# The last layer taken token tile by token tile among the last output products, and the first loads cut to 256 KB

## The chip, the cores and the metric

The kernel runs on one NeuronCore of a Trainium2 chip. The metric is the device time of one execution in microseconds (us), the median over the runs. TensorE (PE) does the matrix products, VectorE (DVE), ScalarE (ACT) and GpSimd (POOL) the element work, and the SyncE queue (SP) issues nearly all transfers. The engines run side by side and wait for one another by semaphores.

## What is computed

Two token batches of 256 rows (512 tokens, width 512) pass through four residual layers: a product with a context quantised to 8 bits, a feed-forward layer with one chosen unit in each block of 32, a cross attention with 32 query heads and 8 key and value heads, and a layer of 8 low-rank experts of which each token takes one. The last two matter here:

```python
x = x + _L1_xattn_ref(_layernorm(x), ctx_4096, Wq, bq, Wkv, bkv, Wo, bo)   # ends with  o @ Wo + bo
x = x + _L1_ffn_ref(_layernorm(x), route_w, A, Bw)

# _L1_ffn_ref:
logits = jnp.einsum('bsd,ed->bse', x, route_w)
topk_v, topk_idx = jax.lax.top_k(logits, 1)
route_weight = jax.nn.one_hot(topk_idx[..., 0], E) * topk_v
h = jnp.einsum('bsd,erd->bser', x, A)
out = jnp.einsum('bser,eor->bso', route_weight[..., None] * h, Bw)

# _layernorm(x):  (x - mean) / sqrt(var + eps)
```

The chosen expert's output is a product of two terms that are both linear in the normalised row: the top logit and `h`.

## The kernel before

**Exact products from two halves.** A float32 operand is split into a rounded part (`_hi`) and the rest (`_lo`), and a product is the three matmuls of `mm3` (lines 323 to 325): hi·hi, hi·lo, lo·hi. ScalarE writes the `_hi` half out of a PSUM bank, VectorE subtracts it from the bank to get the `_lo` half. So most operands pass TensorE (product or transpose), ScalarE, VectorE, and then TensorE again. The order on each engine is written out by hand, and there are eight PSUM banks.

**The opening.** SP loads two context tiles in one transfer of 512 KB, four pieces of the value weights `wv_raw` of 256 KB, two more context tiles, `x`, the last four context tiles, and the key weights. TensorE turns a context tile (four 128x128 transposes, L523, in bank 2 or 3), ScalarE and VectorE write `ctxT_hi` and `ctxT_lo`, and `project("v", 0, i)` makes the values of tile i (12 matmuls) in bank 0 or 1. TensorE turns tiles 0 and 1 first and then tile i+1 ahead of values i. VectorE spreads and reads the four scalars before it makes `wv_lo`. After the eight value products come `c1`, the keys of the first head groups (`project("k", g, b)`), and four jobs `("c2", 0)` to `("c2", 3)` that turn `c2_rep` (L536). All of these small jobs (`SETUP`) use bank 2 and 3 in turn, so each waits until VectorE has read what stood there two jobs earlier (`c_stack`, L1365, for the `c2` jobs; `c1T_lo`, L1359, for the first of them).

**The end of the attention.** Head group 7 is the last. When its scores are done, TensorE turns the last probability tiles 14 and 15 (L784; they wait for POOL's `normalise`, L468), makes the values of quads 2 and 3 (`values`, 12 matmuls a quad), and the output products `output(g, t)` of the four token tiles (12 matmuls each, out of the heads' results `o` and `wo`). `last_weights` (L838, L839, L843) turns the last layer's weights for later use and stands between output products 1 and 2. Its four pieces share bank 2 and 3, so the third waits for ScalarE's first copy `raT` (L1281). On ScalarE that copy stands behind `root(3)` (L976) and `o_high(3)`; the root waits for VectorE's variance of token tiles 0 and 1, which exists only after output product 1.

**The last layer.** VectorE adds the output product to `x` (L1607), takes mean and variance (L1314, L1316), and normalises two tiles at once with ScalarE's square root between (L1322 to L1334). After the last output product, TensorE turns the normalised tiles (L937, 8 transposes for two tiles), ScalarE copies them (L1290), TensorE multiplies them by the router's and the experts' weights (L944), VectorE picks the expert and gates (L1708 to L1718), TensorE turns the gated rows (L950), ScalarE copies (L1293), TensorE makes the output (L956), VectorE adds it (L1724) and SP stores it, all by batches of two token tiles.

## Time and profile before

| | us |
|---|---|
| time, median of 3 runs (lowest, highest) | 646.96 (644.9, 647.04) |
| time of the profiled execution | 646.21 |
| its span in the trace | 644.3 |
| busy TensorE | 624.2 (97%) |
| busy VectorE, ScalarE, POOL | 417.6, 339.7, 294.1 |
| share of TensorE in the chain that ended last | 89% |

The span runs from the first recorded instruction to the last landing; 1.91 us of the profiled execution's time lie around it. A busy share says how long an engine had an instruction in it; TensorE's matmuls overlap (each is recorded from its start to the modelled end of its output), so the distance between two starts is the price of one, and the recorded duration is longer.
### The profile page before, as it was taken

Reading aid. Unit: us, or ns where it says so; the run is one execution under the profiler, and the core shown is the slowest. Engines: PE = TensorE matmul, PEld = TensorE weight load, DVE = VectorE, ACT = ScalarE, POOL = GpSimd, SP = SyncE. Lnnn points to the kernel's source line nnn. Section 1 sums busy time; section 2 is a strip of 40 time slices with the busy share of each in tenths; the row PEclk is TensorE's granted clock in tenths of the full one; section 3 lists DMA queues with packets and bytes.
Section 4 is the critical chain, followed back from the end, with each engine's and each line's share of the span. In section 5 each row is a group of like instructions: output and inputs, shape, how many; then the busy total and the mean of one; then the engine's idle time right before and its main releaser. Section 6 shows DMA issues by size and latency. Waiting matters only on the chain.

```text
span 644.3 us, 9758 instructions
## 1 busy us (share of the span) xinstructions
PE 624.2 (97%) x3116; PEld 513.6 (80%) x3116; DVE 417.6 (65%) x928; ACT 339.7 (53%) x701; POOL 294.1 (46%) x260
## 2 busy tenths in 40 slices
PE   5989999999999999999999999999999999999987
PEld 4767788888888878888888888888888888888764
DVE  5884607687665586487388478468459558648735
ACT  3465423333333487467467458458458558537611
POOL 2440102211216278467467378378377476535500
PEclk9999999999999999999999999999999999999979
DMA  9303002423110120120120211102012022004001
GB/s 318 107 1 131 1 0 66 131 65 98 65 33 2 65 67 1 66 65 1 65 66 0 65 30 35 65 0 65 24 41 65 0 65 65 0 0 99 1 0 67
DMA packets 22221, 33.84 MB, mean 53 GB/s; under 512 B 5825, under 2 KB 6001, under 8 KB 22201
## 3 DMA queue, kind: packets, MB, share of 16 engines
q1 hardware_dynamic: 22192, 33.59, 16.3%
q8 instruction: 11, 0.18, 0.1%
q14 instruction: 10, 0.07, 0.0%
q10 hardware_dynamic: 8, 0.00, 0.0%
HBM read 32.53 MB, written 1.05 MB: 52 GB/s over the span
## 4 chain that ended last, share of the span: by engine, by line
PE 89%; DVE 6%; ACT 3%; POOL 1%; issue 1%; DMA 1%; POOLq 0%; DVEq 0%; ACTq 0%
PE bank L323 26%; PE bank L325 25%; PE bank L324 25%; PE bank L784 8%; PE bank L597 1%; PE bank L608 1%; ACT prob L1181 1%; PE bank L956 1%; DMA ctx_raw<-in_ctx_dram 1%; PE bank L552 1%; PE bank L619 1%; DVE ctxT_lo L1344 0%; DVE neg_max L1577 0%; DVE xn L1334 0%; DVE xn L1371 0%
## 5 line engine op out<-in xcount | busy, mean ns | idle before, releaser
L468 POOL TENSOR_TENSOR prob<-prob,exp_inv 128x512 f32<-128x512 f32 x128 | 132.8, 1041 | 77.3 <-DVE exp_inv L1584 77.3
L1181 ACT ACTIVATE prob<-bank,neg_bias 128x512 f32<-128x512 f32 x128 | 88.5, 691 | 59.4 <-DVE neg_bias L1579 59.0
L1589 DVE TENSOR_TENSOR probT_lo<-bank,probT_hi 128x512 fp32r<-128x512 f32 x128 | 87.3, 687 | 23.6 <-ACT probT_hi L1190 23.6
L1577 DVE TENSOR_REDUCE neg_max<-bank 128x1 f32<-128x512 f32 x128 | 87.3, 682 | 0.0
L1190 ACT CAST probT_hi<-bank 128x512 fp32r<-128x512 f32 x128 | 73.6, 587 | 19.8 <-PE bank L784 18.7
L784 PE MATMUL bank<-ident,prob 128*128 128x128 f32 x512 | 67.3, 273 | 2.8 <-POOL prob L468 1.4
L784 PEld LDWEIGHTS bank<-ident,prob 128*128 128x128 f32 x512 | 59.4, 140 | 13.0 <-POOL prob L468 2.3
L1571 DVE SCALAR_TENSOR_TENSOR q_lo<-bank,bias_q,q_hi 128x512 fp32r<-128x512 f32 x32 | 24.0, 751 | 55.6 <-ACT q_hi L1166 55.6
L323 PE MATMUL bank<-k_hi,q_hi 128*128 128x512 f32 x128 | 54.1, 423 | 0.0
L448 POOL TENSOR_TENSOR w_lo<-w_raw,w_hi 128x1024 fp32r<-128x1024 f32 x7 | 16.7, 2391 | 81.5 <-ACT w_hi L1126 81.5
L1166 ACT ACTIVATE q_hi<-bank,bias_q 128x512 fp32r<-128x512 f32 x32 | 22.0, 688 | 57.3 <-PE bank L325 57.3
L323 PE MATMUL bank<-wo_hi,o_hi 128*128 128x512 f32 x128 | 51.0, 398 | 0.0
L323 PE MATMUL bank<-xT_hi,wq_hi 128*128 128x512 f32 x128 | 50.6, 395 | 0.3 <-DVE xT_lo L1487 0.3
L323 PE MATMUL bank<-probT_hi,v_hi 128*128 128x512 f32 x128 | 50.8, 397 | 0.0
L325 PE MATMUL bank<-wo_hi,o_lo 128*128 128x512 f32 x128 | 50.7, 396 | 0.0
L324 PE MATMUL bank<-wo_lo,o_hi 128*128 128x512 f32 x128 | 50.6, 396 | 0.0
L325 PE MATMUL bank<-probT_hi,v_lo 128*128 128x512 f32 x128 | 50.2, 392 | 0.0
L325 PE MATMUL bank<-k_hi,q_lo 128*128 128x512 f32 x128 | 50.2, 392 | 0.0
L324 PE MATMUL bank<-k_lo,q_hi 128*128 128x512 f32 x128 | 49.9, 390 | 0.0
L325 PE MATMUL bank<-xT_hi,wq_lo 128*128 128x512 f32 x128 | 49.9, 390 | 0.0
L324 PE MATMUL bank<-xT_lo,wq_hi 128*128 128x512 f32 x128 | 49.8, 389 | 0.0
L324 PE MATMUL bank<-probT_lo,v_hi 128*128 128x512 f32 x128 | 49.8, 389 | 0.0
(200 smaller groups left out, 1406.7 us busy)
## 6 DMA issues: line engine op xcount, KB each, us to landing
wq_raw<-in_L_xattn_Wq_dram SPq DMA_DIRECT2D x32, 256.0 KB, 3.3
wo_raw<-in_L_xattn_Wo_dram SPq DMA_DIRECT2D x32, 256.0 KB, 3.3
w_raw<-in_L_ffn_w_dram SPq DMA_DIRECT2D x7, 512.0 KB, 3.5
w_raw<-in_L_ffn_w2t_dram SPq DMA_DIRECT2D x7, 512.0 KB, 3.6
wk_raw<-in_L_xattn_Wkv_dram SPq DMA_DIRECT2D x2, 1024.0 KB, 8.9
ctx_raw<-in_ctx_dram SPq DMA_DIRECT2D x2, 512.0 KB, 5.0
wv_raw<-in_L_xattn_Wkv_dram SPq DMA_DIRECT2D x4, 256.0 KB, 5.1
x<-in_x_dram SPq DMA_DIRECT2D x2, 512.0 KB, 7.7
```

The source lines that it names most:

```text
L323: nc.tensor.matmul(dst, left(0), right(0), start=start, stop=False)
L324: nc.tensor.matmul(dst, left(0), right(1), start=False, stop=False)
L325: return nc.tensor.matmul(dst, left(1), right(0), start=False, stop=stop)
L448: nc.gpsimd.tensor_tensor(w2[1][:, :, :], w2_raw[:, :, :], w2[0][:, :, :], ALU.subtract).then_inc(w2_lo, 1)
L468: nc.gpsimd.tensor_tensor(prob[:, u % 4, :], prob[:, u % 4, :], exp_inv[:, u:u + 1].to_broadcast([P, CTX]), ALU.mult).then_inc(prob_made, 1)
L784: ins = nc.tensor.transpose(bank[2 + u % 2][:, m * P:(m + 1) * P], prob[:, u % 4, m * P:(m + 1) * P], ident[:, :])
L1166: nc.scalar.activation(q[0][:, head, :], q_bank(s, head), ACT.Identity, bias=bias_q[:, head:head + 1]).then_inc(q_hi, 1)
L1181: nc.scalar.activation(prob[:, u % 4, :], s_bank(u), ACT.Exp, bias=neg_bias[:, u:u + 1], scale=SCALE, accum_out=exp_sum[:, u:u + 1]).then_ ...
L1190: nc.scalar.copy(probT[quad % 2][0][:, :, j * P:(j + 1) * P], bank[2 + u % 2][:, :].rearrange("p (m n) -> p m n", m=MT)).then_inc(pT_hi, 1)
L1571: nc.vector.scalar_tensor_tensor(q[1][:, head, :], q_bank(s, head), bias_q[:, head:head + 1], q[0][:, head, :], ALU.add, ALU.subtract).the ...
L1577: nc.vector.tensor_reduce(neg_max[:, u:u + 1], s_bank(u), AX_X, ALU.max, negate=True).then_inc(nb_made, 1)
L1589: nc.vector.tensor_tensor(probT[quad % 2][1][:, :, j * P:(j + 1) * P], bank[2 + u % 2][:, :].rearrange("p (m n) -> p m n", m=MT), probT[qu ...
```

## The change

**Opening.** The first context transfer is cut in two of 256 KB, and the second of them is issued behind the second piece of the value weights. TensorE turns tile 0 alone, starts the values of tile 0 after it, and turns tile 1 between their first and second quarter. It then turns tiles 2 and 3, and from there on tile i+2 ahead of values i. The first eight value products use banks 0, 1, 6 and 7, the four `c2` jobs banks 4 to 7 (the quantised products, which use these later, now wait for the `c2` readers). VectorE makes `wv_lo` before it spreads the scalars, and makes the last quantised context tiles after the low keys.

**End.** The last layer's normalisation is taken apart. VectorE adds the output product and sums the row in one instruction (`tensor_tensor_reduce`), and writes `512·x - sum` in two halves of 256 columns; ScalarE squares these with an accumulated sum; and because the layer is quadratic in the normalised row, the division by the variance is one factor `inv_var` at the gating, without a square root. Everything is done for one token tile at a time. `last_weights` moves ahead of values quad 3 and needs no copy between its pieces; output product 0 is split around the transposes of probability tiles 14 and 15; and the last layer's steps stand between the output products 1, 2 and 3. The last tile's output is made, added and stored in two halves, the second half by ScalarE's queue.

```diff
-CTX_LOADS = ((0, 2), (2, 4), (4, 8))
+SETUP_BANKS = (2, 3, 2, 3, 2, 3, 2, 3, 2, 3, 4, 5, 6, 7, 2, 3, 2, 3, 2, 3)
+CTX_LOADS = ((0, 1), (1, 2), (2, 4), (4, 8))
-KV_BANKS = (0, 1) * 12 + (5, 6, 7, 4) + (0, 1, 2, 3)
+KV_BANKS = (0, 1, 6, 7) * 2 + (0, 1) * 8 + (5, 6, 7, 4) + (0, 1, 2, 3)
...
             def last_weights():
                 pe.wait_ge(ld_last, 16 * (2 + KD))
+                pe.wait_ge(pT_lo, UNITS * NKV)
                 for kk in range(KD):
-                    if kk >= 2:
-                        pe.wait_ge(raT_read, kk - 1)
...
+            def turn_tile(t):
+                for half in range(2):
+                    pe.wait_ge(xc_made, 2 * t + half + 1)
...
+            def experts(t):
...
+                for kk in range(KD):
+                    pe.wait_ge(xT3_read, 2 * t + kk // 2 + 1)
+                    ins = nc.tensor.matmul(hidden(t), xT3[:, t, kk * P:(kk + 1) * P], raT[:, kk, :],
+                                           start=(kk == 0), stop=(kk == KD - 1))
+                ins.then_inc(routed, 1)
...
+            def last_group_end(g):
+                for m in range(MT):
+                    values(g, 2, m)
+                output(g, 0, True, range(2))
+                transpose_p(g, 14)
+                transpose_p(g, 15)
+                output(g, 0, True, range(2, G))
+                last_weights()
...
-            context_high(1)
             value_weights_high(0)
+            context_high(1)
+            context_high(2)
             evacuate("v", 0, 0)
...
+            def tile_squares(t):
+                act.wait_ge(xc_made, 2 * t + 2)
...
+                nc.scalar.activation(sq_out[:, :], xn_last[:, t, :], ACT.Square, accum_out=squares[:, t:t + 1]).then_inc(sq_made, 1)
...
+            tile_squares(0)
+            o_high(NKV - 1, 3)
+            tile_copies(0)
+            tile_squares(1)
+            tile_copies(1)
+            gated_copy(0)
+            tile_copies(2)
+            tile_squares(2)
+            gated_copy(1)
+            gated_copy(2)
+            tile_copies(3)
+            tile_squares(3)
+            gated_copy(3)
...
+            def add_last_output(t):
...
+                nc.vector.tensor_tensor_reduce(out=x[:, t, :], in0=out_bank(t, True), in1=x[:, t, :], scale=1.0, scalar=0.0,
+                                               op0=ALU.add, op1=ALU.add, accum_out=tile_sum[:, t:t + 1]).then_inc(wo_added, 1)
...
+                for half in range(2):
+                    cols = slice(half * DIM // 2, (half + 1) * DIM // 2)
+                    nc.vector.tensor_scalar(xn_last[:, t, cols], x[:, t, cols], float(DIM), tile_sum[:, t:t + 1],
+                                            ALU.mult, ALU.subtract).then_inc(xc_made, 1)
...
+            add_last_output(0)
+            o_low(NKV - 1, 3)
+            add_last_output(1)
+            route(0)
+            add_last_output(2)
+            route(1)
+            route(2)
+            add_last_output(3)
+            for t in range(2):
+                last_addition(t)
+            route(3)
+            for t in (2, 3):
+                last_addition(t)
```

`route(t)` is seven instructions: top logit, first position of it (three), the factor `inv_var` out of the squares (two), and the gated rows. `last_addition(t)` adds the layer's output to `x`.

TensorE at the very start of the program. Before (`ctx_raw` are context tiles, `wv` the value weights, the waits are semaphores of transfers and of VectorE):

```order
L523 MATMUL bank2<-ident,ctx_raw_76 128x128 [waits ld_ctx0,pool_const]
L523 MATMUL bank2<-ident,ctx_raw_76 128x128 x3
L523 MATMUL bank3<-ident,ctx_raw_76 128x128 [waits ld_ctx0]
L523 MATMUL bank3<-ident,ctx_raw_76 128x128 x3
L677 MATMUL bank4<-ident,scal_rows_69 128x4 [waits scal_spread]
L323 MATMUL bank0<-wv_hi_53,ctxT_hi_51 128x512 [waits wv_lo,setup_low]
L324 MATMUL bank0<-wv_lo_54,ctxT_hi_51 128x512
```

And after:

```order
L550 MATMUL bank2<-ident,ctx_raw_76 128x128 [waits ld_ctx0,pool_const]
L550 MATMUL bank2<-ident,ctx_raw_76 128x128 x3
L346 MATMUL bank0<-wv_hi_53,ctxT_hi_51 128x512 [waits wv_lo,setup_low]
L347 MATMUL bank0<-wv_lo_54,ctxT_hi_51 128x512
L348 MATMUL bank0<-wv_hi_53,ctxT_lo_52 128x512
L550 MATMUL bank3<-ident,ctx_raw_76 128x128 [waits ld_ctx1]
L550 MATMUL bank3<-ident,ctx_raw_76 128x128 x3
L346 MATMUL bank0<-wv_hi_53,ctxT_hi_51 128x512 [waits wv_lo]
```

The turning of tile 1 and of the scalars has moved behind the first value products.

TensorE where the last layer's weights are turned, in head group 7. Before (`a_raw`, `r_raw`, `b_raw` are these weights, `wo` and `o` the operands of an output product):

```order
L325 MATMUL bank1<-wo_hi_101,o_lo_106 128x512
L838 MATMUL bank2<-ident,a_raw_109 128x128 [waits ld_last]
L839 MATMUL bank2<-ident,r_raw_110 128x8
L838 MATMUL bank3<-ident,a_raw_109 128x128
L839 MATMUL bank3<-ident,r_raw_110 128x8
L838 MATMUL bank2<-ident,a_raw_109 128x128 [waits raT_read]
L839 MATMUL bank2<-ident,r_raw_110 128x8
```

And after:

```order
L348 MATMUL bank0<-wo_hi_101,o_lo_106 128x512
L878 MATMUL bank2<-ident,a_raw_109 128x128 [waits pT_lo,ld_last]
L879 MATMUL bank2<-ident,r_raw_110 128x8
L878 MATMUL bank2<-ident,a_raw_109 128x128
L879 MATMUL bank2<-ident,r_raw_110 128x8
L878 MATMUL bank3<-ident,a_raw_109 128x128
L879 MATMUL bank3<-ident,r_raw_110 128x8
```

The wait for the copy (`raT_read`) is gone, and the block stands behind output product 0 instead of 1.

TensorE behind the first half of output product 3. Before, the whole layer followed the output products:

```order
L325 MATMUL bank7<-wo_hi_101,o_lo_106 128x512
L937 MATMUL bank0<-ident,xn_last_107 128x128 [waits raT_read,xn_made]
L937 MATMUL bank0<-ident,xn_last_107 128x128 x3
L937 MATMUL bank1<-ident,xn_last_107 128x128 [waits raT_read,xn_made]
L937 MATMUL bank1<-ident,xn_last_107 128x128 x3
L944 MATMUL bank4<-raT_115,xT3_108 128x136 [waits xT3_read,bT_read]
```

And after (`xn_last` is turned, `raT` the weights of router and experts, `bT`, `whT` the operands of the layer's output):

```order
L897 MATMUL bank2<-ident,xn_last_107 128x128 [waits xT3_read,xc_made]
L897 MATMUL bank2<-ident,xn_last_107 128x128
L911 MATMUL bank5<-raT_115,xT3_108 128x136 [waits xT3_read,o_lo]
L911 MATMUL bank5<-raT_115,xT3_108 128x136 [waits xT3_read] x3
L922 MATMUL bank0<-bT_112,whT_113 128x512 [waits whT_read]
L911 MATMUL bank4<-raT_115,xT3_108 128x136 [waits xT3_read,gated]
L911 MATMUL bank4<-raT_115,xT3_108 128x136 [waits xT3_read] x3
L346 MATMUL bank7<-wo_hi_101,o_hi_105 128x512 [waits exp_made,o_lo]
```

The turning, the experts and the output of single tiles now stand ahead of the second half of output product 3.

## Rows read from the trace of the kernel before

**Rows 1.** Waits of PE over the span: us in total, times, longest.

```profile
PE bank L838 <- ACT raT L1281: 2.4, 1, 2.4
...
PE bank L536 <- DVE c_stack L1365: 2.1, 2, 1.7
PE bank L784 <- POOL prob L468: 1.4, 2, 1.1
...
PE bank L323 <- DVE v_lo L1349: 0.4, 2, 0.2
...
PE bank L536 <- DVE c1T_lo L1359: 0.4, 1, 0.4
```

**Rows 2.** Timeline of PE, opening: start, us, instruction [idle before <-releaser].

```profile
4.36 1.94 PE L523 MATMUL bank<-ident,ctx_raw 128*128 128x128 f32 x8 [4.36 <-DMA ctx_raw<-in_ctx_dram]
...
8.58 0.77 PE L323 MATMUL bank<-wv_hi,ctxT_hi 128*128 128x512 f32 x1 [2.09 <-DVE wv_lo L1340]
...
11.28 0.45 PE L323 MATMUL bank<-wv_hi,ctxT_hi 128*128 128x512 f32 x1
...
12.72 0.60 PE L523 MATMUL bank<-ident,ctx_raw 128*128 128x128 f32 x4
...
15.93 0.60 PE L523 MATMUL bank<-ident,ctx_raw 128*128 128x128 f32 x4
```

**Rows 3.** DMA issues, opening (three short windows): size of one, us to landing.

```profile
ctx_raw<-in_ctx_dram SPq DMA_DIRECT2D x1, 512.0 KB, 3.5
...
wv_raw<-in_L_xattn_Wkv_dram SPq DMA_DIRECT2D x1, 256.0 KB, 4.4
...
ctx_raw<-in_ctx_dram SPq DMA_DIRECT2D x1, 1024.0 KB, 10.1
```

**Rows 4.** Timeline of SP, ACT and DVE, opening.

```profile
1.25 1.91 SPq L338 DMA_DIRECT2D wv_raw<-in_L_xattn_Wkv_dram  x4
...
4.82 0.50 SPq L334 DMA_DIRECT2D ctx_raw<-in_ctx_dram  x1
...
5.48 0.58 ACT L980 CAST ctxT_hi<-bank 128x512 fp32r<-128x512 f32 x1 [1.84 <-PE bank L523]
...
6.82 2.27 ACT L991 CAST wv_hi<-wv_raw 128x512 fp32r<-128x512 f32 x4
...
7.75 2.50 DVE L1340 TENSOR_TENSOR wv_lo<-wv_raw,wv_hi 128x512 fp32r<-128x512 f32 x4
...
31.93 0.67 DVE L1344 TENSOR_TENSOR ctxT_lo<-bank,ctxT_hi 128x512 fp32r<-128x512 f32 x1
```

**Rows 5.** Timeline of PE, end of the last head group and last layer.

```profile
604.86 0.66 PE L784 MATMUL bank<-ident,prob 128*128 128x128 f32 x4 [1.10 <-POOL prob L468]
...
619.14 0.48 PE L838 MATMUL bank<-ident,a_raw 128*128 128x128 f32 x1 [2.40 <-ACT raT L1281]
...
628.86 1.03 PE L937 MATMUL bank<-ident,xn_last 128*128 128x128 f32 x8
630.23 2.09 PE L944 MATMUL bank<-raT,xT 128*128 128x136 f32 x16 [0.33 <-ACT xT L1290]
...
638.46 2.74 PE L956 MATMUL bank<-bT,whT 128*128 128x512 f32 x6
```

**Rows 6.** Stretches: length, PE, PEld, DVE, ACT, POOL busy, PEclk, DMA, GB/s.

```profile
621.00:625.50 4.50, 4.50 (x13) 3.57 (x12) 0.04 (x1) 0.59 (x1) 0.00 (x0) 0.50 0.00 0
...
629.00:633.00 4.00, 3.15 (x26) 2.74 (x25) 3.32 (x11) 1.28 (x3) 0.00 (x0) 1.00 0.00 0
```

**Rows 7.** Groups by form, 603 us to the end: busy, mean ns | idle before.

```profile
L1607 DVE TENSOR_TENSOR x<-bank,x 128x512 f32<-128x512 f32 x4 | 2.8, 692 | 11.6 <-PE bank L325 11.6
```

**Rows 8.** Timeline of DVE, last layer.

```profile
636.39 0.17 DVE L1708 TENSOR_REDUCE top<-bank 128x2 f32<-128x16 f32 x1 [1.50 <-PE bank L944]
...
637.63 0.49 DVE L1718 TENSOR_TENSOR wh<-bank,r_gate 128x128 f32<-128x128 f32 x2
...
641.24 0.69 DVE L1724 TENSOR_TENSOR x<-bank,x 128x512 f32<-128x512 f32 x1 [0.17 <-PE bank L956]
```

More of the change, by code:

```diff
@@ L291, in freed_by, with last_of @@
             return (setup_low if by_vector else setup_read), count
+        def last_of(banks, n):
+            return max((m for m in range(n) if banks[m] == banks[n]), default=None)
         def kv_bank(n):
@@ L566, in project @@
                     for kk in range(KD):
+                        if kk == 1 and between is not None:
+                            between()
                         if half == 0:
@@ L812, in output_bank, with output @@
                     pe.wait_ge(o_lo, 4 * g + 4)
-            def output(g, t, last):
+            def output(g, t, last, parts=range(G)):
                 if last:
@@ L820, in output @@
                     output_bank(g, t)
-                for j in range(G):
+                for j in parts:
                     output_part(g, t, j, last)
@@ L844, in last_weights, with turn_gated, layer_output @@
                 ins.then_inc(bT_made, 1)
+            def turn_tile(t):
+                for half in range(2):
+                    pe.wait_ge(xc_made, 2 * t + half + 1)
+                    if half == 1 and t < 2:
+                        pe.wait_ge(raT_read, 2)
+                    elif half == 1:
+                        pe.wait_ge(xT3_read, 2 * (t - 2) + 2)
+                    for kk in range(2):
+                        at = (2 * half + kk) * P
+                        ins = nc.tensor.transpose(turned_half(t, half)[:, kk * P:(kk + 1) * P], xn_last[:, t, at:at + P], ident[:, :])
+                    ins.then_inc(xT3_made, 1)
+            def experts(t):
+                if t == 0:
+                    pe.wait_ge(raT_read, 2)
+                    pe.wait_ge(bT_read, 1)
+                elif t == 1:
+                    pe.wait_ge(o_lo, 4 * NKV)
+                else:
+                    pe.wait_ge(gated, t - 1)
+                for kk in range(KD):
[3 more added lines that the diff above has]
+                ins.then_inc(routed, 1)
+            def turn_gated(t):
+                pe.wait_ge(gated, t + 1)
+                nc.tensor.transpose(gated_turned(t), wh[:, t, :], ident[:, :]).then_inc(whT_made, 1)
+            def layer_output(t):
+                pe.wait_ge(whT_read, t + 1)
+                for to, cols in added_part(t):
+                    nc.tensor.matmul(to, whT[:, t * P:(t + 1) * P], bT[:, cols], start=True, stop=True).then_inc(out_made, 1)
             def pair(g, p):
@@ L1316, in tile_moments, with layer_norm @@
                 note(nc.vector.bn_aggr(moments[:, t, :], stats[:, t, :]))
-            def layer_norm(n, tiles=range(TT), between=None, meanwhile=None):
-                at = slice(tiles[0], tiles[-1] + 1)
+            def layer_norm(n, meanwhile=None):
+                at = slice(0, TT)
                 noted()
@@ L1330, in layer_norm @@
                 link(nc.vector.tensor_tensor(rstd[:, at], ln_b[:, at], ln_c[:, at], ALU.mult))
-                if between is not None:
-                    between()
-                for t in tiles:
-                    nc.vector.tensor_scalar((xn if n < 3 else xn_last)[:, t, :], x[:, t, :], moments[:, t, 0:1],
+                for t in range(TT):
+                    nc.vector.tensor_scalar(xn[:, t, :], x[:, t, :], moments[:, t, 0:1],
                                             rstd[:, t:t + 1], ALU.subtract, ALU.mult).then_inc(xn_made, 1)
@@ L1621, in pair, with last_addition @@
                 inverse(g, 2 * p)
+            def last_addition(t):
+                for part, (src, cols) in enumerate(added_part(t)):
+                    dve.wait_ge(out_made, t + part + 1)
+                    nc.vector.tensor_tensor(x[:, t, cols], src, x[:, t, cols], ALU.add).then_inc(x_final, 1)
             def group_head(g, first):
```

321 lines of the change are left out of this document (159 added, 162 removed).

## The prediction, made before the changed kernel was run

> **What bounds the kernel now.** I read the page first (TensorE busy for 97% of the span, 89% of the chain that ended last), then the waits of TensorE, then its timeline at both ends. In a kernel like this a change pays where TensorE stands still, where it runs at half clock, or where work follows the last product. The reader is to see in [rows 1, 2] that its waits add up to little and lie almost all in the first 50 us and the last 40: the first context load 4.36 us, the first product 2.09, the transposes of `c2` 2.1 and 0.4, the values 0.4, POOL's last probability tiles 1.4, and one of 2.4 for ScalarE's copy of the router's weights. The middle of the program has nearly none, and the change leaves it alone. So the result is the sum of two ends, and time gained at the first should be carried unchanged to the last.
>
> Two prices recur. A block of 4 transposes and 12 products of 512 columns takes 15.93 - 12.72 = 3.21 us; eight transposes last 1.03 with their tail, about 0.10 each, so 12 products cost 2.8, or 0.23 each [rows 2, 5]. At half clock one costs 0.43: six of them and their start-up fill 8.58 to 11.28 [rows 2].
>
> **Opening, part by part.** Before, 512 KB land 3.5 us after the issue, the eight transposes start at 4.36, and the first product at 8.58, held by VectorE's first `wv_lo` at 7.75 [rows 2 to 4]. That one stands behind both context tiles on ScalarE (`wv_hi` from 6.82) and VectorE. After:
> - Half the bytes. Between the landing of these 512 KB (about 4.3) and that of tiles 4 to 7 (4.82 + 10.1 = 14.9) the queue delivers the 3.7 MB that were issued between, 0.34 MB a us [rows 3, 4]; 256 KB less are then 0.7 us less, and tile 0 is there at 3.65. The bounds are nothing gained, if the fixed part of the 3.5 us rules, and 1.7 us, half of it.
> - Transposes 3.65, ScalarE's high half 1.1 us behind their start as before (5.48 behind 4.36), low half to 6.1, first `wv_hi` 5.3 to 5.9 (before it landed at 1.25 + 4.4 = 5.65 [rows 3, 4], and 256 KB less now stand ahead of it), first `wv_lo` 6.0 to 6.7. The first product starts at 6.7 instead of 8.6.
> - Three products at half clock to 8.0, tile 1's transposes to 8.9 (it now lands where the second piece after it did, near 6.8), then nine products. The last piece lands where it did, its high half is done by 9.1 (6.82 + 2.27) and its low half by 9.8 [rows 4], when it is not yet wanted. The clock rose 2.7 us after the start before [rows 2]. If it does so again, the values of tile 0 end at 11.3, if it rises at the same moment of the program, 12.1. I take 11.7 against 12.72: **1.0 us**, with 0.6 and 1.4 as bounds.
> - Four banks for the values take away the two waits for `v_lo`: **0.4 us** [rows 1]. What is next there is VectorE's own list. It finishes the low half of context tile 7 at 31.93 + 0.67 = 32.6 before [rows 4]; with its first tasks about 1.7 us earlier it is done at 30.9, and TensorE wants it at 30.9. That is a tie, so this gain has no reserve.
> - `c2` in banks 4 to 7 takes away 2.1 + 0.4 = **2.5 us** [rows 1], since nothing else is written there; its new wait for the low half of the last values is met a microsecond or more earlier. The second half of the context quantisation moves behind the low keys; its product is wanted more than 10 us later.
> - `x` and the other context tiles are one issue later, in a queue that is backed up anyway; tiles 4 to 7 land at 14.9 [rows 3] and are now wanted at 15.3, since TensorE turns two tiles ahead: hidden, with 0.4 us to spare.
>
> Opening: 1.0 + 0.4 + 2.5 = 3.9 us.
>
> **End, part by part.** All times are on the clock of the trace of before. TensorE is free at 603.6 and then waits for POOL until 604.86 and once more [rows 5]. Now it has quad 2's other six products and half of output product 0 to do first. It does the six to 605.0, waits some 0.2 for the low half of quad 1's results, does half of product 0 to 606.6, both transposes to 607.4, the other half to 608.8. `last_weights` now waits for the low half of tile 15, two steps of ScalarE and VectorE behind its transposes (2.0 us in all, an estimate: 0.4 of transposes, 0.3 of hop, and 0.58 and 0.69 for the two [rows 4, 7] with their hops): 609.1. So 0.5 us of waits stand where [rows 1] has 1.4.
>
> The twelve transposes of `last_weights` cost about 1.9 (0.36 for a pair of `a` and `r`), without the 2.4 us wait of [rows 5]. The wait had a second price: the clock stood at 0.50 afterwards [rows 6]. From 619.14 to 628.86 lie 9.7 us [rows 5]; half of the block (1.1) and 24 products (5.5) would be 6.6, so 3.1 us were the low clock. With no pause longer than 0.3 us here I expect 1.00 throughout.
>
> Then in order, each with its end: values of quad 3 613.8, turn tile 0 614.2, output 1 617.0, experts 0 618.0 (16 expert matmuls take 2.09 for two tiles, so 1.0 a tile [rows 5]), output 2 620.8, turn 1 and gate 0 621.3, half of output 3 622.8, turn 2 623.2, experts 1 624.2, layer output 0 625.0 (six matmuls in 2.74 for three tiles, 0.86 to 0.9 each [rows 5]), experts 2 626.0, the other half of output 3 **627.5**.
>
> Who has to be in time. VectorE per tile: the adding sum, two halves of the centring, a route. The adding sum is not in the trace. Its lower bound is the plain addition, 0.69 [rows 7], its upper bound two passes, 1.4; I take 0.8, near the plain one, as it reads the same operands, plus 0.1 for writing the sum. The halves are between 0.17 (a tiny instruction) and 0.69 (512 columns) [rows 7, 8]; I take 0.4, and 0.33 for the second behind it, in the middle. The route is seven instructions; the old six small ones take (637.63 - 636.39) = 1.24, 0.21 each [rows 8], so 6 x 0.21 + 0.3 = 1.5. Four tiles cost VectorE 4 x 3.0 = 12 us between 609 and 632, and each tile's is finished before TensorE asks for it up to tile 2 (route 0 ends at 620.3 and is wanted at 621.2; route 1 at 625.9 against 627.5; route 2 at 627.75 against 627.55, a wait of 0.2). ScalarE's half copy costs less than the 0.58 of a whole one [rows 4]; I take 0.37, and 0.8 for the square with its sum (0.58 and an estimated 0.2 for writing the sum). Together 1.8 a tile with the gated copy, less than TensorE's time per tile; they are not late.
>
> Behind 627.5 the chain of tile 3 is bare: gate 1 and 2 and layer output 1 to 629.0, VectorE's sum 627.75 to 628.5, halves to 629.3, last transposes 629.5, half copies to 630.2, experts 3 630.8, layer output 2 meanwhile, route 3 631.0 to 632.5, transpose and copy 633.1, two half outputs 634.0, two half additions 634.65. From VectorE's last addition to the end of the span it took 644.3 - 641.93 = 2.4 [rows 8]: 637.0. The half store on its own queue may give back 0.1 to 0.3, not counted. So 15.4 us from the first instruction of the layer at 628.86 [rows 5] become 9.5 from 627.5.
>
> End: 644.3 - 637.0 = 7.3 us.
>
> **Sum.** 3.9 + 7.3 = 11.2 us off the profiled execution's own 646.21: 635.0. The median of the three runs is 646.96, the lowest 644.9; the profiled one lies between, so the same sum may come out at 635.7 by the median. I forecast 635.
>
> **Rivals.**
> - *The adding sum costs two passes* (1.4 us). It stands bare once, for tile 3, and delays tile 2's route: +0.6 and up to another +0.6, 636.2. For it: an instruction with an accumulated result that the trace does not have; against: one of its operands is in PSUM, as in the 0.69 addition. The Trainium skill (Vector Engine (DVE) Microarchitecture Reference, Points that are easy to get wrong) says that the scalar-tensor-tensor form loses half its throughput with two non-bf16 sources in SBUF. Here one source is in PSUM; by that rule's letter it would not bite, and if it did the sum would be this rival's.
> - *VectorE takes over the opening.* For it: the tie at tile 7, and before the chain that ended last ran through VectorE in this stretch; POOL and VectorE also stretch each other there. Then the 1.0 and 0.4 are lost and part of the `c2` gain moves to another wait; all 3.9 lost gives 638.9.
> - *The first load comes no sooner.* 0.7 less: 635.7.
> - *The clock falls in the bare end.* Behind 629 TensorE has waits of 0.2 to 0.9 us between short bursts. If it drops there, experts 3 and layer outputs 2 and 3 (2.7 us) double: 637.7. Against: in 629 to 633 of before, with waits like the 0.33 of [rows 5], the level stayed at 1.00 [rows 6].
> - *Slower than before: the whole new tail at half clock.* Mechanism: the tail is cut into short jobs with small waits, and the level falls near 609, where the waits for quad 1 and tile 15 lie close together, and does not come back. Then 48 products cost 0.2 more each, and experts and layer outputs (7.4 us) double: +9.6 + 7.4 = 17 us, 652.0. It ends slower once about two thirds of this come true. For it: one wait of 2.4 us was followed by 6.5 us at the low level [rows 5, 6]. Against: none of the new waits is above 0.3 us before 629. The Trainium skill (TensorE: Matmul & The Clock Gate, A second HAM failure mode: psum-queue depth-cycling) tells of a kernel whose clock fell again and again from micro-idles between groups of matmuls. By that rule this rival would be likely; the row of 629 to 633, five separate short groups at 1.00, speaks against it.
>
> **How the numbers follow.** Forecast 0.50, adding sum 0.13, VectorE in the opening 0.17, first load 0.05, clock in the bare end 0.12, slower 0.03. About 0.5%, 3.2 us, is what a measurement of this kernel can tell from no change: the line is at 643.7. All cases but the last lie below it; leaving room for two of them together, faster 0.94, same 0.03, slower 0.03. The forecast's own range is 633 to 637 (opening 2.9 to 4.9, end 6.3 to 8.3); with the rivals 632.5 to 640.
>
> **What would show it.** First product near 6.7 and tile 0's values done near 11.7; no wait at the `c2` transposes, none above 0.3 at values 5 to 7; the same distance from the keys to the last group as before; no wait and no clock of 0.50 at `last_weights`; the last output product ending 9.5 us before the end of the span; the adding sum near 0.8. Wrong would be: a clock of 0.50 anywhere between the turning of the weights and the last output product, a wait at an expert or gate step above 0.5 before the last output product, or a middle that is longer by what the opening gained.

## The result, and the profile after

| | before | after |
|---|---|---|
| time, median (lowest, highest) | 645.94 (644.9, 647.04), 4 runs | 635.38 (635.3, 636.43), 4 runs |
| profiled execution, own time | 646.21 | 635.3 |
| its span | 644.3 | 633.5 |
| busy TensorE | 624.2 (97%) | 620.6 (98%) |

The ratio is 0.9842, with a 95% interval of 0.982 to 0.9863: 10.6 us less by the medians, 10.8 by the two spans. 635 was forecast, with 633 to 637 as the range.

I cut both traces at one event that each has: the eight transposes of probability tiles 12 and 13 of the last head group (601.33 before, 597.26 after). What lies ahead of it became 4.07 us shorter, what lies behind it went from 42.97 to 36.24, 6.73 us shorter. In the experiments below I call the second stretch the tail.

Waits of TensorE over the span of after (total, times, longest), against [rows 1]:

```profile
PE bank L550 <- DMA ctx_raw<-in_ctx_dram: 3.6, 1, 3.6
PE bank L346 <- DVE wv_lo L1425: 2.1, 1, 2.1
...
PE bank L917 <- DVE wh L1718: 1.3, 2, 1.0
...
PE bank L922 <- ACT whT L1330: 0.4, 1, 0.4
...
PE bank L911 <- ACT xT L1326: 0.3, 1, 0.3
PE bank L878 <- DVE probT_lo L1674: 0.3, 1, 0.3
```

The waits for `raT` (2.4), for POOL's `prob` (1.4), for `c_stack` (2.1), for `c1T_lo` (0.4) and for `v_lo` (0.4) are gone. New are only the gates (`wh`), of which the long one lies behind the last output product, and 0.3 ahead of the turning of the weights.

TensorE and ScalarE in the opening of after, start, length, instruction, idle before, against [rows 2, 4]:

```profile
3.62 1.09 PE L550 MATMUL bank<-ident,ctx_raw 128*128 128x128 f32 x4 [3.62 <-DMA ctx_raw<-in_ctx_dram]
...
6.82 0.77 PE L346 MATMUL bank<-wv_hi,ctxT_hi 128*128 128x512 f32 x1 [2.11 <-DVE wv_lo L1425]
...
8.22 1.26 ACT L1057 CAST wv_hi<-wv_raw 128x512 fp32r<-128x512 f32 x2 [0.89 <-DMA wv_raw<-in_L_xattn_Wkv_dram]
...
10.37 0.63 PE L346 MATMUL bank<-wv_hi,ctxT_hi 128*128 128x512 f32 x1
10.79 0.46 PE L347 MATMUL bank<-wv_lo,ctxT_hi 128*128 128x512 f32 x1
...
11.80 0.39 PE L348 MATMUL bank<-wv_hi,ctxT_lo 128*128 128x512 f32 x1
```

The first product comes 1.76 us sooner, and tile 0's values end (the next work of TensorE stands at 12.1) 0.6 sooner. In the opening the level of TensorE's clock has to be read from the length of its products, for the clock column says 1.00 until the level first rises, in all traces. In the kernel before, over four products of 0.63:

```profile
10.00:11.00 1.00, 1.00 (x4) 0.80 (x3) 0.90 (x6) 0.00 (x0) 0.00 (x0) 1.00 1.06 410
```

Later in the program products of 128x512 that last 0.63 go with a column of 0.50 and those of 0.39 with 1.00 (rows of `tail_only` and `root_clear` below). So I read 0.63 as the half level here too; why the column does not show it is open. The transfers are not the reason for the slow products: the DMA share is 1.04 to 1.07 on both sides of the change of length. By this reading the clock rose at 10.8, in the kernel before at 11.28.

TensorE, VectorE and ScalarE behind the last output product of after, against [rows 5, 8]:

```profile
623.27 0.39 PE L348 MATMUL bank<-wo_hi,o_lo 128*128 128x512 f32 x1
...
623.96 0.68 DVE L1698 CUSTOM_DVE_ANT_0 x<-bank,x 128x512 f32<-128x512 f32 x1
...
624.56 0.08 DVE L1698 DVE_READ_ACCUMULATOR2_ANT tile_sum<- 128x1 f32 x1
624.68 0.61 DVE L1703 TENSOR_SCALAR xn_last<-x,tile_sum 128x256 f32<-128x256 f32 x2
625.13 0.67 PE L897 MATMUL bank<-ident,xn_last 128*128 128x128 f32 x4
...
626.08 1.17 PE L911 MATMUL bank<-raT,xT 128*128 128x136 f32 x8 [0.29 <-ACT xT L1326]
...
627.29 0.17 DVE L1711 TENSOR_REDUCE top<-bank 128x1 f32<-128x8 f32 x1 [0.79 <-PE bank L911]
...
628.66 0.35 DVE L1718 SCALAR_TENSOR_TENSOR wh<-bank,inv_var,r_gate 128x128 f32<-128x128 f32 x1
...
629.07 0.33 PE L917 MATMUL bank<-ident,wh 128*128 128x128 f32 x1 [0.96 <-DVE wh L1718]
...
629.75 1.13 PE L922 MATMUL bank<-bT,whT 128*128 128x256 f32 x4 [0.35 <-ACT whT L1330]
630.49 0.86 DVE L1734 TENSOR_TENSOR x<-bank,x 128x256 f32<-128x256 f32 x2 [0.88 <-PE bank L922]
```

This is the bare chain in order: add and sum, centre, transpose, experts, route, gate, output, add; the store then ends the span at 633.5. The clock beside it, against [rows 6]:

```profile
621.00:623.00 2.00, 2.00 (x13) 1.68 (x12) 1.70 (x9) 0.00 (x0) 0.00 (x0) 1.00 0.00 0
623.00:625.50 2.50, 2.17 (x10) 1.05 (x9) 2.36 (x9) 0.53 (x2) 0.00 (x0) 1.00 0.01 3
625.50:629.00 3.50, 2.31 (x13) 1.28 (x11) 2.50 (x10) 1.27 (x4) 0.00 (x0) 1.00 0.38 146
```

### The profile page after: what moved, and what is told of

The parts are those of the page before. It is cut to its first block, busy times and chain, and to the rows that moved or that the text cites. A ratio compares the mean times of both kernels' runs of the same rounds, so it can differ in the third digit from the quotient of the medians.

```text
span 633.5 us, 9779 instructions
## 1 busy us (share of the span) xinstructions
PE 620.6 (98%) x3118; PEld 511.7 (81%) x3118; DVE 414.5 (65%) x929; ACT 340.9 (54%) x710; POOL 293.6 (46%) x260
## 4 chain that ended last, share of the span: by engine, by line
PE 95%; DVE 3%; ACT 1%; DMA 0%; issue 0%; ACTq 0%
PE bank L346 27%; PE bank L348 27%; PE bank L347 26%; PE bank L823 8%; PE bank L634 1%; PE bank L550 1%; PE bank L911 1%; PE bank L645 1%; DVE probT_lo L1674 1%; PE bank L585 1%; PE bank L656 1%; ACT prob L1247 0%; DVE neg_max L1662 0%; DMA ctx_raw<-in_ctx_dram 0%; PE bank L922 0%
```

## The experiments

Each was timed beside runs of the kernel before on the same chip. Those lay higher there than in the first comparison (medians 648.5, 648.8 and 647.1), so times are held against that median, and parts of the program against the cut named above. The kernel after was timed again only beside the last three variants; where another one is held against its 635.38 or 636.3, the difference of the medians is known to no better than about 1 us, and the traces decide. My theory: the two ends are independent and add up; the opening gains by the smaller load and the free banks, the end by the root that is gone. The rivals are in the expectations.

**Each end alone.** One part of the change's diff at a time on the kernel before. `open_only` takes the bank lists, the loads and the order of the context tiles; `tail_only` all the rest.

```
open_only
-CTX_LOADS = ((0, 2), (2, 4), (4, 8))
+CTX_LOADS = ((0, 1), (1, 2), (2, 4), (4, 8))
-KV_BANKS = (0, 1) * 12 + (5, 6, 7, 4) + (0, 1, 2, 3)
+KV_BANKS = (0, 1, 6, 7) * 2 + (0, 1) * 8 + (5, 6, 7, 4) + (0, 1, 2, 3)
+SETUP_BANKS = (2, 3, 2, 3, 2, 3, 2, 3, 2, 3, 4, 5, 6, 7, 2, 3, 2, 3, 2, 3)
...
```

> The kernel before with the opening of the change alone. Theory (the two ends add up): TensorE reaches the last head group about 4.1 us earlier than in the kernel before, the end stays as it was with its 2.4 us wait and the low clock behind it, and the time falls by 4.1 us, ratio 0.9937. Rival (the middle takes the gain back, or part of the 4.1 us seen at the last group comes from the other part of the change): less than 3 us. The chunk loop of the feed-forward layer should tell whether the 0.05 us a chunk that it lost in the changed kernel go with the opening: theory yes, 12.86 us a chunk; if it is a matter of where the program lies in memory it can be either.

> The kernel before with the end of the change alone. Theory (additive): 6.7 us less, ratio 0.9896, all in the stretch behind the transposes of probability tiles 12 and 13. Rival (the two parts need each other): under 5.5 us or over 8.

`open_only` 642.27 (639.13 to 642.37), ratio 0.9886 (0.9857 to 0.9916). `tail_only` 642.0 (639.55 to 642.54), ratio 0.9885 (0.9861 to 0.991). In the traces `open_only` reaches the cut at 597.40, 3.93 us ahead of before, with the old tail of 43.0; `tail_only` has the new tail of 36.31. So in the traces the ends add up: 3.93 + 6.66 = 10.6, against 10.8 for both.

By the medians they do not. `open_only` is 6.2 us under the kernel before and `tail_only` 6.5, together more than the change itself, and the ratio of 0.9937 expected of `open_only` lies outside its interval. Eight of the 13 runs of the kernel before that these were held against took 648.5 to 649.4 us at a mean granted clock of 0.992, and three took 645.5 to 646.2 at 0.997. The next lines suggest a reason, but no trace of such a long run of the kernel before was taken, so it is not shown.

The old opening in `tail_only` also showed something that the trace of before had not. TensorE around the `c2` transposes of `tail_only`:

```profile
46.51 0.66 PE L555 MATMUL bank<-ident,c_rep 128*128 128x128 f32 x4 [1.75 <-DVE c_stack L1430]
47.52 0.44 PE L555 MATMUL bank<-ident,c_rep 128*128 128x128 f32 x2 [0.36 <-DVE c_stack L1430]
...
48.53 0.63 PE L340 MATMUL bank<-ctxT_hi,wk_hi 128*128 128x512 f32 x1
...
49.00:50.00 1.00, 1.00 (x4) 0.81 (x3) 1.00 (x2) 0.00 (x0) 0.00 (x0) 0.50 0.00 0
...
51.09 0.63 PE L340 MATMUL bank<-ctxT_hi,wk_hi 128*128 128x512 f32 x1
```

Products of 0.63 instead of 0.39: after the wait the clock was at the half level for 3 us, which costs 1.5. In `weights_packed` below, with the same opening, it was too (products of 0.63 from 47.85 to 50.41); in the trace of before and of `root_clear` it was not. So the same wait is followed by the fall in some executions and not in others. Of the nine traces with the new opening and without this wait, eight show no fall in the opening; the ninth, `warm_variance`, has one at 8 us, behind a wait of 1.91 for the value weights.

**Only the pause removed.** The kernel before, with its weights turned into two wide bank pieces and read by two copies, so that nothing waits for `raT`.

```
weights_packed
-                        pe.wait_ge(raT_read, kk - 1)
-                    nc.tensor.transpose(bank[2 + kk % 2][:, 0:ER], a_raw[:, kk * P:(kk + 1) * P], ident[:, :])
+                    to = bank[2 + kk // 2][:, kk % 2 * (ER + EXP):(kk % 2 + 1) * (ER + EXP)]
+                    nc.tensor.transpose(to[:, 0:ER], a_raw[:, kk * P:(kk + 1) * P], ident[:, :])
...
```

> The kernel before, with one thing changed: the last layer's weights are turned in two banks of two pieces, so that TensorE does not wait for ScalarE's copy between them. Theory (most of the end's gain is this wait and the half clock behind it): no wait of 2.4 us, the granted clock stays at 1.00, output products 2 and 3 take 5.5 us instead of 7.7, and the last output product ends about 5.5 us earlier; as the layer then waits for nothing else, the time falls by 4.5 to 5.5 us, and the rest of the change (the layer by tiles among the products, the missing root) is worth only 1 to 2 us more. Rival (the interleaving is what pays): the pause moves to the start of the last layer, because the normalised tiles 0 and 1 are not ready any sooner, and the time falls by under 3 us.

646.64 (643.57 to 649.09, 10 runs), ratio 0.998 (0.9957 to 1.0003): a change of 1.3 us that cannot be told from none. The theory (4.5 to 5.5 us) fell in this form. The rival had the size right, under 3 us, but not the place: the pause moved to output product 2 and not to the start of the layer. All three engines in its trace:

```profile
621.02 0.20 ACT L977 ACTIVATE ln_b<-ln_a 128x2 f32<-128x2 f32 x1 [8.02 <-DVE ln_a L1324]
621.13 0.67 ACT L1199 ACTIVATE o_hi<-bank,bias_v 128x512 fp32r<-128x512 f32 x1
...
622.25 0.75 DVE L1602 SCALAR_TENSOR_TENSOR o_lo<-bank,bias_v,o_hi 128x512 fp32r<-128x512 f32 x1
...
623.06 0.50 PE L323 MATMUL bank<-wo_hi,o_hi 128*128 128x512 f32 x1 [2.03 <-DVE o_lo L1602]
...
625.98 0.63 PE L323 MATMUL bank<-wo_hi,o_hi 128*128 128x512 f32 x1
```

`raT` was only the first to be late. ScalarE had stood 8.02 us ahead of the root; behind it in the same queue waits the high half of the last attention result, then VectorE's low half, and output product 2 needs both. The pause (2.03) and the low clock moved there. The new theory: it is the root's place in the two queues.

**The root out of the way.** `weights_packed`, with that high half ahead of the root on ScalarE, and the low half ahead of product 1's adding on VectorE. The root and the layer over two tiles stay.

```
root_clear
+                    o_high(g, 3)
                     nc.scalar.activation(unread[:, :], rstd[:, 0:1], ACT.Sqrt)
                     root(3, slice(0, 2))
-                o_high(g, 3)
...
+                    o_low(g, 3)
                     add_output(g, 1, True)
-                    layer_norm(3, range(2), between=lambda: o_low(g, 3))
+                    layer_norm(3, range(2))
```

> The kernel before with the packed last weights (which alone moved the pause to output product 2) and with the high and low half of the last attention output (quad 3) taken ahead of the root of tiles 0 and 1 on ScalarE and ahead of product 1's adding on VectorE. Theory A (the pause under the last products is the root's place in the two queues, not the root's own time): no wait over 0.5 us of TensorE between 618 and 627, a granted clock of 1.00 there, the last product ends 4.5 us earlier than in the kernel before, and the old chain of 15.3 us stands behind it: 4 to 5 us under the kernel before on the same chip, so still 0.5 to 1.5 us over the kernel that has the new end alone. Rival B (the layer by tile is what gives the time, and a root left in its place costs elsewhere): the products end earlier, and the end is not: within 2 us of the kernel before. Rival C (the clock falls whatever the waits): the clock is at half for 3 us or more there and the gain is under 3 us.

643.53 (640.95 to 643.88), beside 648.82: ratio 0.9923 (0.99 to 0.9946), 5.3 us by the medians. Theory A holds. The stretch in which two wide pauses had stood:

```profile
618.00:624.00 6.00, 6.00 (x31) 4.99 (x30) 3.67 (x12) 1.25 (x4) 0.00 (x0) 1.00 0.00 0
```

TensorE is busy in all 6.00 us at a clock of 1.00.

**The layer behind all products.** The kernel after with output products 1 to 3 first, and its layer by tile afterwards.

```
layer_behind
+                output(g, 1, True)
+                output(g, 2, True)
+                output(g, 3, True)
                 turn_tile(0)
-                output(g, 1, True)
...
-                output(g, 3, True, range(2))
-                output(g, 3, True, range(2, G))
```

> The changed kernel with all output products ahead of the last layer on TensorE, the layer itself by token tiles and without a root as changed. Theory (interleaving hides about 5.2 us of the layer's TensorE work behind which the last tile's chain is bare): the last product ends 5.2 us earlier than in the changed kernel, and the layer behind it then takes some 14 us instead of 10; a loss of about 4 us on the changed kernel, 639.5. Rival (by tiles and without a root is enough, the order does not matter): within 1.5 us of the changed kernel. Rival on the clock: with many short waits behind the last product the granted clock falls to 0.50 and the loss is over 6 us.

639.28 (638.67 to 640.2), ratio 0.9856 (0.9837 to 0.9875), 3.0 to 3.9 us over the kernel after by the medians, 3.55 in the tail. Two rows of TensorE and the clock:

```profile
618.88 0.39 PE L348 MATMUL bank<-wo_hi,o_lo 128*128 128x512 f32 x1
...
628.34 0.33 PE L917 MATMUL bank<-ident,wh 128*128 128x128 f32 x1 [1.71 <-DVE wh L1717]
...
623.00:632.00 9.00, 6.97 (x41) 4.85 (x41) 7.05 (x27) 3.33 (x11) 0.00 (x0) 1.00 0.12 43
```

The waits are 1.38, 1.71 and 0.96 at three gates, and the clock stays at 1.00 through them. My expectation had 14 us behind the last product; it was 18.9. The loss of 4 us that I forecast came about by luck: its own parts, 5.2 us sooner and 4 us more behind, add up to a gain of 1.2. What the runs show is 5.14 sooner and 8.69 more. With these five the tail can be taken apart (from the cut to the start of the last output product, and from there to the end of the span):

| kernel | to the last product | behind it | tail |
|---|---|---|---|
| before | 27.30 | 15.67 | 42.97 |
| `weights_packed` | 25.84 | 15.67 | 41.51 |
| `root_clear` | 21.94 | 15.67 | 37.61 |
| `layer_behind` | 20.87 | 18.92 | 39.79 |
| after | 26.01 | 10.23 | 36.24 |

5.36 of the 6.73 us come without touching the layer. The other 1.37 are all the rest of the new end, and not the layer by tile alone. TensorE's waits in `root_clear`, ahead of probability tiles 14 and 15:

```profile
605.14 0.66 PE L784 MATMUL bank<-ident,prob 128*128 128x128 f32 x4 [1.12 <-POOL prob L468]
...
606.14 0.66 PE L784 MATMUL bank<-ident,prob 128*128 128x128 f32 x4 [0.34 <-POOL prob L468]
```

`layer_behind` has neither of them, since other products stand ahead of these transposes; it has one of 0.27 at the weights instead. It does the same work up to the last product in 20.87 us, `root_clear` in 21.94. So this reordering is worth 1.07. The old layer behind it would give 20.87 + 15.67 = 36.54, an estimate from the table that no run tests, and then some 0.3 us are left for going by tile among the products: it adds 5.14 us ahead of the last product and takes 5.44 off behind it. By tile and behind all products, as in `layer_behind`, it costs 3.25 us more than the old layer (18.92 for 15.67).

**The banks of `c2`.** The kernel after with setup work back in banks 2 and 3, and without the wait for the last values that the free banks needed.

```
c2_banks_back
-SETUP_BANKS = (2, 3, 2, 3, 2, 3, 2, 3, 2, 3, 4, 5, 6, 7, 2, 3, 2, 3, 2, 3)
+SETUP_BANKS = (2, 3) * 10
...
```

> The kernel after with all setup work back in two banks. Theory A (the step of 2.5 us of the prediction): waits of 1.7 and 0.35 us at the c2 transposes and 0.4 at c1 come back, and the time is 2 to 2.5 us over the kernel after: 637.4 to 637.9. Rival B: after such a wait the granted clock falls to one half for about 3 us, as in two of the three runs seen with the old opening, which adds about 1.6 us: 639 to 639.5 where it happens. Rival C: the four value banks alone have removed the waits' cause (VectorE no longer late): 635.4.

638.37 (637.93 to 639.02), ratio 0.9859 (0.9821 to 0.9898); the kernel after, run again later on, had 636.3, and 635.38 at first: 2.1 to 3.0 more. From `c1` to the first quantised tile it takes 12.56 us, the kernel after 10.26: 2.30 more. Waits of TensorE:

```profile
PE bank L554 <- DVE c_stack L1446: 1.5, 1, 1.5
...
PE bank L563 <- DVE c1T_lo L1440: 0.4, 1, 0.4
```

Theory A, 2 to 2.5 us, agrees with the 2.30 of the trace; the median lies above the 637.4 to 637.9 that it gave. The clock did not fall here.

**The first load.** The kernel after with 512 KB first.

```
big_first_load
-CTX_LOADS = ((0, 1), (1, 2), (2, 4), (4, 8))
+CTX_LOADS = ((0, 2), (2, 4), (4, 8))
...
```

> The kernel after with the first context load of 512 KB again instead of two of 256 KB, and the old order of turning tiles 0 and 1. Theory A (what the trace of after shows, 0.65 us at tile 0's values): first transpose 0.7 us later, at 4.3; the whole 0.65 us come back: 636.0. Rival B (the price of the prediction): 1.0 us, 636.4. Rival C (the clock's rise at the same moment of the program eats the earlier start): 0.2 or less, 635.5.

636.61 (636.14 to 637.31), ratio 0.9836 (0.9797 to 0.9874). Its first transposes start at 4.31, its first product at 7.49 and the next work behind tile 0's values at 13.4, against 3.62, 6.82 and 12.1 in the trace of after. That is 1.3 and not 0.65, and its clock rose only at 12.8. Was that the load? The repeated kernel after (below) answers it.

**Add and sum apart.** The kernel after with two instructions for what one does.

```
sum_apart
-                nc.vector.tensor_tensor_reduce(out=x[:, t, :], in0=out_bank(t, True), in1=x[:, t, :], ...
+                nc.vector.tensor_tensor(x[:, t, :], out_bank(t, True), x[:, t, :], ALU.add).then_inc(wo_added, 1)
...
+                link(nc.vector.tensor_reduce(tile_sum[:, t:t + 1], x[:, t, :], AX_X, ALU.add))
```

> The kernel after with the adding of a token tile and its sum in two instructions instead of one. Theory A: the adding takes 0.69 us as before and the sum another 0.5 to 0.6 behind a link of 0.05; only tile 3's stands in the bare chain: 0.6 us over the kernel after, 636.0. Rival B (the fused instruction costs two passes, 1.4 us, which the trace of after already speaks against with 0.69): no change, 635.4. Rival C (tiles 0 to 2 aren't hidden either, since routing on VectorE sets the pace of the end): 1.5 us or more, 637.

636.74 (636.51 to 636.95), ratio 0.9836 (0.9798 to 0.9874). VectorE on tile 3:

```profile
624.67 0.68 DVE L1698 TENSOR_TENSOR x<-bank,x 128x512 f32<-128x512 f32 x1
625.38 0.69 DVE L1700 TENSOR_REDUCE tile_sum<-x 128x1 f32<-128x512 f32 x1
626.11 0.62 DVE L1703 TENSOR_SCALAR xn_last<-x,tile_sum 128x256 f32<-128x256 f32 x2
```

The tail is 37.22, 0.98 more than after. 0.7 of it stand in the bare chain (the centring starts 1.44 behind the adding, in after 0.72), and 0.3 ahead of it, since the last product starts 26.30 behind the cut instead of 26.01: the earlier tiles are not wholly hidden. So A's place is right and its size small, and C has a share. The fused instruction costs 0.68 and 0.08 here, close to the plain addition's 0.68.

**The clock in the opening, and a shorter route.** The kernel after once more; then with products that nobody reads ahead of and behind the first transposes; then with tile 3's inverse variance ahead of its route; then with both.

```
warm
+            for _ in range(16):
+                nc.tensor.matmul(bank[7][:, 0:P], ones_b[:, :], ones_b[:, :], start=True, stop=True)
             pe.wait_ge(pool_const, 2)
             setup_job("ctx", 0)
+            for _ in range(18):
+                nc.tensor.matmul(bank[7][:, 0:P], ones_b[:, :], ones_b[:, :], start=True, stop=True)
variance_first
             def route(t):
+                if t == TT - 1:
+                    variance(t)
                 dve.wait_ge(routed, t + 1)
...
```

> The kernel after once more, as what the three beside it on the same chip are held against: 635.4 to 636.5.

> The kernel after with 34 products of 128x128 that nobody reads, 16 ahead of context tile 0's transposes and 18 behind them, so that TensorE works from 2 us on while it would wait for the first weights. Theory A (the opening lost 0.35 us of its step of 1.0 because the clock rose only at 10.9 us, whenever the first product started): the rise comes ahead of 8 us, products of tile 0 take 0.23 us each instead of 0.43, and what then holds them is the landing of the value weights; worked out from their rows tile 0's values end at 10.7 instead of 12.0: 634.1 if all 1.3 us come through. Rival B (VectorE, 0.05 us from the path at context tile 7, or the loads hold what comes behind): the start is earlier and the time is not, 635.4 or within 0.3 of the kernel after. Rival C (the clock's rise depends on something else than TensorE's work): rise at 10 us or later, 635.4.

> The kernel after with the two instructions that make the inverse variance of token tile 3 ahead of the wait for its router product. Theory A (the chain behind the last product is a bare one, so two small instructions of 0.17 us with their link come off it): 0.35 us less, 635.0. Rival B (the sum of squares comes too late for VectorE to have them done before the router product): no change, 635.4.

> Both edits together, the early products and the inverse variance ahead. Theory A (they act at two ends of the program and add up): 1.65 us under the kernel after, 633.8. Rival B (the opening's gain doesn't come through): 635.0.

Beside 647.1 for the kernel before: `after_again` 636.3 (636.24 to 636.94), ratio 0.9837 (0.982 to 0.9855); `warm` 635.52 (634.86 to 636.41), 0.9822 (0.9803 to 0.984); `variance_first` 635.69 (635.3 to 636.86), 0.9829 (0.981 to 0.9848); `warm_variance` 635.56 (635.0 to 635.86), 0.9821 (0.9804 to 0.9838). The intervals overlap; no version is shown to beat the kernel after, and the 634.1 expected of `warm` and the 633.8 of `warm_variance` did not come.

`after_again` is the control that `big_first_load` needed. It has the small load and a first product at 6.97, and its clock too rose late, at 12.7; the work behind tile 0's values stands at 13.07. Against it the big load costs 0.3, not 1.3. TensorE in `warm`:

```profile
1.66 1.89 PE L712 MATMUL bank<-ones_b 128*128 128x128 bf16 x16 [1.66 <-DVE ones_b L1510]
...
6.89 0.47 PE L346 MATMUL bank<-wv_hi,ctxT_hi 128*128 128x512 f32 x1 [0.39 <-DVE wv_lo L1430]
...
10.31 0.50 PE L346 MATMUL bank<-wv_hi,ctxT_hi 128*128 128x512 f32 x1 [1.30 <-DVE wv_lo L1430]
...
11.57 0.39 PE L348 MATMUL bank<-wv_hi,ctxT_lo 128*128 128x512 f32 x1
```

The clock is full from the first product, and tile 0's values end at 11.9 all the same: TensorE now waits 1.30 for the third piece of the value weights. So a clock that rises at 10.8, as in the trace of after, costs 0.2 against the landing of the weights, and one that rises at 12.7 costs 1.2. Nor are these 0.2 carried on: at 16.11 `warm` waits 0.20 for the next context load, and its `c1` starts at 34.81, in the trace of after at 34.65. `warm` guards against the late rise and wins nothing else; of theory A the first half holds, and rival B's second half.

`variance_first` takes the two instructions out of the route, as meant, and its tail is 36.36 instead of 36.24. VectorE on tile 3:

```profile
627.18 0.17 DVE L1710 RECIPROCAL inv_var<-inv_var 128x1 f32<-128x1 f32 x1
627.86 0.17 DVE L1719 TENSOR_REDUCE top<-bank 128x1 f32<-128x8 f32 x1 [0.51 <-PE bank L911]
```

The inverse is done at 627.35, and TensorE's experts had started at 626.21. In the trace of after the route starts 1.21 behind that start (627.29 behind 626.08), here 1.65, and in `warm_variance` 1.65 again. The 0.39 saved are lost in this. Rival B has the result (no change) but not the cause: the inverse was ready just before 627.42, where the route would have started by the 1.21 of the kernel after. Why the route starts 0.44 later is open.

## Why the prediction was right, and where it was not

- *The opening's first step, 1.0 us: 0.6, at its lower bound.* Loads and transposes came as worked out (3.62 for 3.65, first product 6.82 for 6.7). The mis-sized term is the clock: it rose 4.0 us after the first product and not 2.7, and the prediction took the middle between that and a rise at the same moment of the program (values done at 12.1, as they were). Neither is a rule: the first products start between 6.7 and 8.6 in these traces, and the rise lies between about 10 (`sum_apart`) and about 13.7 (`tail_only`), in `after_again` 1.9 us later than in the same kernel before. So this term varies with the execution. With an equally late clock the load alone is worth 0.3.
- *`v_lo`, 0.4, and the tie at tile 7:* the waits are gone, and the tie held. VectorE starts the low half of tile 7 at 29.94 and not 31.93 [rows 4]. `c1` starts 1.28 us sooner than before, of which these two steps explain 1.0.
- *`c2`, 2.5: right in kind, 3.1 in size.* From `c1` to the first quantised tile the kernel before takes 13.35 us and the kernel after 10.26. The banks alone are 2.30 of that (`c2_banks_back`). The prediction priced the waits by their idle entries, and a wait costs TensorE more: two blocks of four transposes start 0.97 apart around an idle entry of 0.38 (39.14 and 40.11 in the trace of before), and without a wait a block costs about 0.4. Left out was that the clock could fall behind that wait. It adds 1.5 in the traces that have it, so it may also be a reason that the kernel before spreads over 644.9 to 649.4 and the kernel after only over 635.3 to 636.9.
- *The opening as a sum, 3.9: 4.37 at the first quantised tile, 4.07 at the cut.* That this is so near is in part luck: 0.4 us too much in the first step and 0.6 too little at `c2` offset each other, and 0.3 were lost in the middle.
- *The middle, unchanged: not quite.* The lead was 4.37 at the first quantised tile (49.28 and 44.91) and 4.07 at the cut. From there to the cut before takes 552.05 and after 552.35. It is not the change's instructions: `weights_packed`, which has neither the new opening nor the new end, takes 552.37, `open_only` 552.32, `tail_only` 552.34, and `root_clear` 552.03. What sets it is open.
- *The end, 7.3: 6.73.* Up to the last product the list came out: it ends at 623.5, where 627.5 less the lead of 4.07 is 623.4, with a wait of 0.33 at gate 2 for 0.2. No clock below 1.00 there. Behind it 10.0 us passed for 9.5. The mis-sized terms are tile 3's: its route started 0.36 late (627.29 for 631.0 - 4.07) and took 1.72 for 1.5, since two of its instructions cost 0.23 and 0.29 and the last 0.35; from the gated rows to the end of the last addition it took 2.34 for 2.15; the store took 2.15 behind the last addition for 2.4. The adding sum, 0.68 + 0.08, was inside its bounds at the low end, and the two halves of the centring were 0.61 for 0.73.
- *The reason behind the end: half right.* The prediction priced the wait for `raT` at 2.4 us and the low clock behind it at 3.1, 5.5 in all. The sum holds: `root_clear` gets 5.36. But removing that wait alone gives 1.46 us in the trace (`weights_packed`) and in the time nothing that can be told from none. The other 3.90 come from moving the two halves of the last attention result ahead of the root. The new end does both, so the number came out although the prediction named only the first. What the title puts first, the layer by tile, is worth about 0.3 us by the estimate above.
- *The rivals.* Two passes: no, 0.68. VectorE in the opening: no. First load no sooner: no. The clock in the bare end and the slower case: no. The rule of the Trainium skill (TensorE: Matmul & The Clock Gate, A second HAM failure mode: psum-queue depth-cycling) tells of a kernel whose clock swung between its two levels because TensorE idled briefly between groups of products. These traces do not agree for such short groups: in `layer_behind` the clock was 1.00 through three waits of up to 1.71 us. Yet a single wait of 1.75 in `tail_only` and of 2.4 in [rows 5, 6] was followed by the half level.

## What to carry to other kernels

When an engine waits, look at what stands behind the late instruction in the same queue before you remove the wait: the next one may stop TensorE for as long. Cut the traces at an event that all variants have; the tails of six kernels that have the new end unchanged then agree within 0.07 us (36.24 to 36.31), where their medians differ by up to 6.6 us. Work by tile costs more in total (18.92 us for 15.67 behind the last product) and can pay only where it lies among work that keeps the main engine busy; here it then gave about 0.3 us, an estimate. Price each part of a change with several parts: moving other products ahead of a late operand gave 1.07.

## What the runs showed that I had not expected

- The clock rose to its full level between about 10 and 13.7 us in the twelve traces without early products, and 1.9 us apart in two of one and the same kernel. With 34 unread products from 1.66 us on it was full at 6.9.
- After a wait of 1.7 us at the `c2` transposes the clock fell for about 3 us in two of four traces (`tail_only`, `weights_packed`) and stayed full in two (before, `root_clear`), as it did after 1.55 us in `c2_banks_back`. In `warm_variance` it was full at 7.51, after a wait of 1.91, and at half from about 8.05 to 11.4.
- An addition of 128x512 from PSUM with its sum costs 0.68 us and 0.08 to read the sum; apart, the sum costs 0.69 more.
